# Second attention: score copies of a slot in pairs, sums of squares behind them, query norm ahead of batch 1's keys

**Trace summary.** How to read it: one execution, slowest core, us unless ns; L and a number is a source line. 1 busy time by engine, 2 the same in 40 slices (tenths; PEclk the granted TensorE clock), 3 DMA queues, 4 the chain that set the end, 5 groups by cost and what they waited for, 6 DMA issues and landing times. The chain is left out here.

```text
span 1786.6 us, 35172 instructions
## 1 busy us (share of the span) xinstructions
PE 1562.7 (87%) x11991; PEld 1278.4 (72%) x11991; DVE 1289.9 (72%) x3669; ACT 933.6 (52%) x1732; POOL 887.2 (50%) x770
## 2 busy tenths in 40 slices
PE   5899999999999999689767999999999898865895
PEld 5788888888888888678644666666666666653774
DVE  3288888888888887357457888888888887738545
ACT  2455555555555555224125666666766676622442
POOL 2266644455555440010267667776766676003756
PEclk9999999999999999899888999999999999986897
DMA  4542233322222321620110000001000005034585
GB/s 153 185 107 71 71 85 95 87 70 80 70 70 70 88 62 27 242 77 1 43 50 22 20 20 20 20 20 37 20 20 20 20 20 196 2 142 179 156 147 150
DMA packets 92721, 135.37 MB, mean 76 GB/s; under 512 B 13488, under 2 KB 73424, under 8 KB 91952
## 3 DMA queue, kind: packets, MB, share of 16 engines
q1 hardware_dynamic: 82704, 114.02, 21.3%
q0 software_dynamic: 4368, 11.41, 3.3%
q10 hardware_dynamic: 5520, 8.26, 1.2%
HBM read 107.91 MB, written 33.48 MB: 79 GB/s over the span
## 5 line engine op out<-in xcount | busy, mean ns | idle before, releaser
L528 ACT CAST a_pT_hi<-a_t 125x512 fp32r<-125x512 f32 x336 | 175.3, 595 | 277.1 <-PE a_t L477 277.1
L1439 PEld LDWEIGHTS a_t<-ident,a_probs 112*125 112x125 f32 x1536 | 205.0, 188 | 75.9 <-issue 44.9
L1634 DVE TENSOR_SCALAR_CACHE_REDUCE a_probs<-a_s 112x500 f32<-112x500 f32 (+1 forms) x384 | 246.2, 664 | 9.3 <-PE a_s L1416 5.5
L576 DVE CUSTOM_DVE_ANT_0 a_probs<-a_s,cx_mask_add 128x500 f32<-128x500 f32 x336 | 216.9, 674 | 48.8 <-issue 48.7
L1439 PE MATMUL a_t<-ident,a_probs 112*125 112x112 f32 x1536 | 239.5, 282 | 7.7 <-ACT a_pT L1541 5.5
L589 DVE TENSOR_TENSOR a_pT_lo<-a_t,a_pT_hi 125x512 fp32r<-125x512 f32 x336 | 210.9, 683 | 10.7 <-ACT a_pT_hi L528 10.4
L1549 ACT ACTIVATE a_probs<-a_probs,a_row_min 112x1484 f32<-112x1484 f32 x128 | 197.4, 1542 | 33.2 <-DVE a_row_min L1657 33.2
L1541 ACT COPY a_pT<-a_t 125x448 f32<-125x448 f32 x192 | 102.0, 531 | 169.0 <-PE a_t L1439 169.0
L550 ACT ACTIVATE a_probs<-a_probs,a_row_min 128x1500 f32<-128x1500 f32 x112 | 175.6, 1568 | 16.7 <-DVE a_row_min L581 16.7
L42 POOL TENSOR_TENSOR cx_cT_hi<-cx_rawT,cx_ones 128x1500 fp32r<-128x1500 f32 x16 | 43.0, 2687 | 276.5 <-DMA cx_raw<-in_ctx 276.5
L477 PEld LDWEIGHTS a_t<-ident,a_probs 128*125 128x125 f32 x1344 | 163.5, 187 | 11.3 <-ACT a_probs L550 3.0
(11 more groups left out here) (391 smaller groups left out, 3676.8 us busy)
## 6 DMA issues: line engine op xcount, KB each, us to landing
ew_routed<-in_expert_w SPq DMA_DIRECT2D x4, 3072.0 KB, 23.2
cx_rawT<-in_ctxT SPq DMA_DIRECT2D x16, 750.0 KB
cx_raw<-in_ctx SPq DMA_DIRECT2D x16, 750.0 KB
a_rawT<-in_ctxT SPq DMA_DIRECT2D x16, 750.0 KB, 4.2
y_d<-in_expert_w SPq DMA_DIRECT2D x1, 7552.0 KB, 25.7
y_d<-mx_y SPq DMA_DIRECT2D x59, 128.0 KB, 2.5
cx_q_raw<-q_d SPq DMA_DIRECT2D x16, 448.0 KB, 14.3
c_raw<-o_d SPq DMA_DIRECT2D x4, 1792.0 KB, 9.1
```

Of the source, the lines that this page charges most:

```text
L528: act.copy(pT_hi[unit][:, 4 * f:4 * f + 4, r * RT:(r + 1) * RT], t_ps[f][0:KT, :].rearrange("p (k t) -> p k t", t=RT)).then_inc(turn_hi, 1)
L576: ins = dve.tensor_tensor_reduce(probs[s % 2][:, keys], s_ps[c][:, 0:CK], cx.mask_add[p][:, keys], -SCALE, BIG, ALU.add, ALU.min, part_min ...
L1439: mm = pe.transpose(bank[0:KT, r * TT:(r + 1) * TT], probs[u % 2][:, r, j * KT:(j + 1) * KT], ident[0:TT, 0:TT])
L1634: dve.tensor_scalar(probs[p][:, r, c * CK:c * CK + end], s_ps[0:TT, r, 0:end], -SCALE, BIG, ALU.mult, ALU.min, accum_out=part_min[:, p, r, ...
```

**Timings so far.**

| what | value |
|---|---|
| median of 3 runs | 1789.57 us |
| profiled execution | 1788.38 us, span 1786.6 us |
| busy share of the span | TensorE 87%, VectorE 72%, ScalarE 52%, GpSimd 50% |
| second attention's rounds | from about 927 us to 1570 us of the span |
| granted TensorE clock in 980 to 1540 us | 1.00 |

**Task.**

```python
x = x + tanh(g_xattn[0]) * _L0_xattn_ref(_layernorm(x), ctx_1024, mask, ...)      # first attention
x = x + tanh(g_ffn[0])   * _L0_ffn_ref(_layernorm(x), W1, W2, W3)
x = x + tanh(g_xattn[1]) * _L1_xattn_ref(_layernorm(x), ctx_1024, ...)            # second attention
x = x + tanh(g_ffn[1])   * _L1_ffn_ref(_layernorm(x), router_w, ...)              # experts

def _L1_xattn_ref(x, y, ...):            # x 16x56x256, y 16x1500x128; 16 heads of 16; DCA = 16
    y_dca, y_main = y[:, -DCA:, :], y[:, :-DCA, :]
    kv_dca = (y_dca @ Wkv_dca + bkv_dca).reshape(b, DCA, 2, H, HD)
    k_dca, v_dca = _ln(kv_dca[:, :, 0], kn_dca_w, kn_dca_b), kv_dca[:, :, 1]
    q = _ln((x @ Wq + bq).reshape(b, s1, H, HD), qn_w, qn_b)
    kv = jnp.concatenate([y_main @ Wk + bk, y_main @ Wv + bv], axis=-1).reshape(b, s2, H, 2 * HD)
    k, v = _ln(kv[..., :HD], kn_w, kn_b), kv[..., HD:]
    ctx = _attn(qT, k.transpose(0, 2, 1, 3), v.transpose(0, 2, 1, 3))             # softmax over 1484 keys
    ctx_dca = _attn(qT, k_dca.transpose(0, 2, 1, 3), v_dca.transpose(0, 2, 1, 3)) # softmax over 16 keys
    return (ctx + ctx_dca) @ Wo + bo
```

**Change tried.** In the rounds, the four copies of a score chunk stand in two slots, two copies in each (slots 0 and 1, 4 and 5, 8 and 9), instead of one in each of four slots; the row minimum goes from slot 3 to slot 1, and the second sum of squares from slot 8 to slot 6. Ahead of the rounds, VectorE takes the query norm before the six key tiles of batch entry 1, TensorE and ScalarE turn the queries after two of these tiles instead of six, and the extra keys' projection (TensorE, ScalarE, VectorE) comes behind the first three key tiles and, on TensorE and ScalarE, the turned tokens.

```diff
@@ tensor
-            pe.wait_ge(dca_loaded, 16)
-            for k in range(2):
-                pe.matmul(t_ps[k][:, :], dcaT[:, k * 128:(k + 1) * 128], hw.w[:, 1, :], start=True, stop=True
-                          ).then_inc(dca_made, 1)
...
             turn_tokens(pe, None, xn, xnT, [s_ps[:, 0, :], s_ps[:, 1, :]], ident, xn_ready, xn_turned, xn_kept, xn_kept)
+            pe.wait_ge(dca_loaded, 16)
+            for k in range(2):
+                pe.matmul(t_ps[k][:, :], dcaT[:, k * 128:(k + 1) * 128], hw.w[:, 1, :], start=True, stop=True
+                          ).then_inc(dca_made, 1)
...
-            for pos in range(AHEAD):
+            for pos in range(2):
                 project(1, pos)
             turn_tokens(pe, None, q, qT, [s_ps[:, 0, :], s_ps[:, 1, :]], ident, q_normed, q_turned, q_turn_kept, q_turn_kept)
+            for pos in range(2, AHEAD):
+                project(1, pos)
...
@@ vector
-            for k in range(2):
-                dve.wait_ge(dca_kept_v, k + 1)
-                dve.tensor_tensor(dkv[:, k, HS:2 * HS], t_ps[k][:, HS:2 * HS], hw.bias[:, 1, :], ALU.add).then_inc(dca_kept_k, 1)
...
             for pos in range(3):
                 keep_keys(0, pos)
+            for k in range(2):
+                dve.wait_ge(dca_kept_v, k + 1)
+                dve.tensor_tensor(dkv[:, k, HS:2 * HS], t_ps[k][:, HS:2 * HS], hw.bias[:, 1, :], ALU.add).then_inc(dca_kept_k, 1)
...
             begin_norms(0)
-            for pos in range(AHEAD):
-                keep_keys(1, pos)
             rsqrt(ch, qr, qv, qt1, qt2)
...
                 dve.tensor_tensor(qh, qh, rh.broadcast_to([TT, 4, H1, HD1]), ALU.mult).then_inc(q_normed, 4)
+            for pos in range(AHEAD):
+                keep_keys(1, pos)
             for t in ITERATIONS:
...
-                    if j < 4 and there(t - 1):
-                        negated(t - 1, 2, j)
-                    if j >= 4 and there(t):
-                        negated(t, j // 4 - 1, j % 4)
-                    if j == 3 and there(t - 1):
+                    if j < 2 and there(t - 1):
+                        negated(t - 1, 2, 2 * j)
+                        negated(t - 1, 2, 2 * j + 1)
+                    if j in (4, 5, 8, 9) and there(t):
+                        negated(t, j // 4 - 1, 2 * (j % 4))
+                        negated(t, j // 4 - 1, 2 * (j % 4) + 1)
+                    if j == 1 and there(t - 1):
                         row_minimum(t - 1)
-                    if j == 1 and there(t - 1):
                         extra_minimum(t - 1)
...
-                    if t % 2 == 0 and j in (2, 8) and b < B:
-                        sum_squares(b, (2, 8).index(j))
+                    if t % 2 == 0 and j in (2, 6) and b < B:
+                        sum_squares(b, (2, 6).index(j))
```

More of the change, by code:

```diff
@@ L1564, in square_queries @@
                 act.activation(sq[:, t, :], q[:, t, :], ACT.Square).then_inc(q_squared, 1)
+            for pos in range(3):
+                keep_values(0, pos)
+            turn_tokens(None, act, xn, xnT, [s_ps[:, 0, :], s_ps[:, 1, :]], ident, xn_ready, xn_turned, xn_kept, xn_kept)
             for k in range(2):
@@ L1568, in _ @@
                 act.copy(dkv[:, k, 0:HS], t_ps[k][:, 0:HS]).then_inc(dca_kept_v, 1)
-            for pos in range(3):
-                keep_values(0, pos)
-            turn_tokens(None, act, xn, xnT, [s_ps[:, 0, :], s_ps[:, 1, :]], ident, xn_ready, xn_turned, xn_kept, xn_kept)
             for t in range(NTILE):
@@ L1579, in _ @@
                         hw.q_affine)
+            for pos in range(2, AHEAD):
+                keep_values(1, pos)
             for t in ITERATIONS:
```

**Outcome.** Run time went down by 2.8%.

The kernel after took 1738.83 us (median of 4 runs, 1737.98 to 1742.05) against 1790.0 us for the kernel before on the same chip: ratio 0.9715, 95% interval 0.9697 to 0.9734. That is 51 us faster; the prediction was 1752 us, with a range of 1738 to 1772 us. The profiled execution spans 1737.2 us, 49.4 us less.

A forecast was written before the change was run, and what follows sets the result against it. TensorE was taken as busiest, idling 1.7 us of each 20.1 us round behind VectorE's fourth copy. Rounds 36 us, start 5 us and extra keys 1 us made 42 us, less 4 us for unseen waits: 1752 us, range 1738 to 1772.

The forecast's parts named there:

- this cause: Second attention: each refill of the four score banks waits for VectorE's fourth copy; TensorE idles 1.7 us of a 20.1 us round.
- both terms of the sum: Shorter rounds of the second attention, 36 us, and an earlier start ahead of them, 5 us plus about 1 us.
- the 4 us taken off: Deduction from the 42 us sum for waits not seen.
- one copy in each slot: In the rounds, VectorE's fourth copy is late because single copies stand between key additions that wait for ScalarE (1.33 us idle).
- the first exponential's wait of 1.44 us: In the rounds, the row minimum follows the fourth copy and the first exponential waits 1.44 us for it.
- The rounds' term: In the second attention's rounds, most of 1.7 us idle time goes: 1.2 us a round, times 30 rounds, 36 us.
- The start: Ahead of the rounds, query transposes come some 6 us sooner, worth 5 us; moving the extra keys' projection adds about 1 us.
- Moving the extra keys' projection: Ahead of the rounds, placing this projection behind the first main keys was worth about 1 us.
- The way to the other side: In the rounds, four copies in a row delay the next tile and key addition, losing about 20 us: 1810 us; slower 0.05.

**Why the prediction was right, and what it sized too small.**

**The main cause, shown.** TensorE refilled the four score banks three times a round and waited before two of the refills for VectorE's last copy out of them; in the steady rounds that was 1.43 us a round (35.7 us in 25 rounds), and with the change it is nothing. A pair of rounds went from 39.61 to 36.57 us, and with the new rounds alone, everything ahead of them as before, the kernel took 1746.11 us: 43.6 us of the 51 us. The prediction named this cause, though it had all three refills wait, where the third did not. Its range of 1738 to 1772 us held by a narrow margin: the measured 1738.83 us lies at its lower end, since both terms of the sum came out larger than forecast and the 4 us taken off were not needed.

**Why the last copy was late.** The prediction put it down to one copy in each slot, among key additions that wait for ScalarE. That is one part of two. The larger wait (25.1 of the 35.7 us) came from the 1.22 us sum of squares, with 0.5 us of the norms' start in every second round, that stood ahead of the last chunk's fourth copy. The rows of the kernel before show the odd round: the sum and the two steps of the norms' start, and only then, at 1190.24 us, the copy for which the scores waited 1.29 us.

```profile
1188.52 1.22 DVE L1612 TENSOR_REDUCE a_var<-cw_wo 125x64 f32<-125x1024 f32 x1
1189.77 0.26 DVE L1618 TENSOR_SCALAR a_var<-a_var 125x192 f32<-125x192 f32 x1
1190.07 0.26 DVE L1622 TENSOR_SCALAR a_k_r<-a_var 125x192 int32<-125x192 int32 x1
```

With only these sums moved behind that copy in the kernel before, this wait vanished and the kernel took 1771.37 us, ratio 0.9914. It gained 15 to 18 us and not the whole wait, in part because the sums and the norms' start now stood ahead of VectorE's next copy of a turned tile: TensorE waited 0.59 us in every second round for the bank that this copy frees. With the pairs the copies end early enough for the sums to stand behind them, and this wait does not come. The smaller wait (10.6 us) fits the prediction's account: with pairs for the last chunk alone it was back at 0.4 us a round, and the kernel took 1752.9 us. With three copies early and only the fourth in its old slot the kernel took 1763.33 us, and the scores waited only where a sum of squares stood ahead of that copy (though not everywhere that one did).

**The exponentials.** The prediction also named the first exponential's wait of 1.44 us for the row minimum, without a term for it in the sum. As far as it was put to the test, that wait was not on the path: with the row minimum alone put back two slots ScalarE waited for it again, 13.1 us in 500 us (28.8 us before the change), and the kernel took 1737.36 us, no slower than with the whole change.

**The rounds' term was too small.** It was 1.2 us times 30 rounds, 36 us. Measured from first to last row minimum it was 42.9 us, 1.38 us for each of 31 rounds, and 1.52 us in the steady part. About 0.5 us a round had been kept back of the 1.7 us of idle time, for VectorE's sums and norms that would hold TensorE back in odd rounds. Such a wait came, but not ahead of a weighing as foreseen: it was 0.50 us in one round of two, a key projection behind the key addition, half of what was deducted. The further 4 us taken off were for waits not seen.

**The start was of about the right size, for a part of the reasons.** It was 6 us in the sum; added to the new rounds it gave 7.3 us (1746.11 to 1738.83 us). The query norm came forward as predicted: first transposes at 917.65 instead of 923.92 us, and GpSimd's query pairs as much sooner. The step from there did not hold: the start of the scores was to hang on GpSimd's work, but the first scores came only 1.9 us sooner (928.93 instead of 930.81 us), behind four key projections. The second ones came 6.9 us sooner (935.69 instead of 942.54 us), in part because the two key projections between waited 3.3 instead of 6.9 us for VectorE's key additions. Moving the extra keys' projection, taken as 1 us, gave nothing: VectorE adds the first query's bias at 893.75 us, before the change at 893.70 us, though the blocks ahead of the second attention had ended 0.6 us sooner. With the old rounds the new start gave 3.4 us and an interval that includes none (0.9952 to 1.0007). In its trace 3.6 us were lost again in the two rounds after the first row minimum, where TensorE's granted clock was 0.75 and 0.92 instead of 0.90 and 1.00 and its busy time 36.13 instead of 32.15 us: it ran longer at the lower of its two levels (1.2 and 2.4 GHz). With the new rounds the clock there was 0.90 and 1.00 with either start, and the gain stayed.

**The way to the other side did not come.** Four copies in a row were to hold the next transposed tile and the next key addition back by more than they gain. They cost at most the 0.50 us in one round of two and next to nothing else: TensorE waited 0.4 us in all of the steady 500 us for a tile that VectorE copies.

**What to carry to other kernels.**

When an engine waits for a buffer, look at what stands ahead of the one instruction that frees it, not only at its slot: a 1.2 us sum that nobody needed yet, placed before the last of four copies (in every second round with 0.5 us of other work), made TensorE wait longer (25.1 us in 25 rounds) than the spacing of the copies did (10.6 us). Put the instructions that free a shared buffer together and the others behind them, but check what then stands behind them: with the sums merely moved back, the next copy of the same engine was late. A long wait beside the bottleneck (here ScalarE's for the row minimum) should be counted as worth nothing until a kernel with that wait alone shows otherwise.

**What the runs showed of the hardware.**

VectorE and GpSimd slowed each other in the start, where each read two operands from SBUF. Timelines, first the kernel before, then the kernel after:

```profile
918.45 1.97 POOL L1300 TENSOR_TENSOR a_vk<-a_vk,a_k_r 125x1024 f32<-125x1024 f32 x1
918.67 1.90 DVE L75 TENSOR_TENSOR a_probs<-a_probs 112x128 f32<-112x128 f32 x1
```

```profile
916.18 2.94 DVE L1728 TENSOR_TENSOR a_probs<-a_probs 112x1024 f32<-112x1024 f32 x2
916.59 1.46 POOL L1291 TENSOR_TENSOR a_n<-a_n 125x192 f32<-125x192 f32 x1
...
918.12 1.37 POOL L1292 TENSOR_TENSOR a_n<-a_n,a_consts 125x192 f32<-125x192 f32 x1
```

Before, a VectorE product of 128 columns that began 0.22 us into a GpSimd product lasted 1.90 us, to just after that one ended (920.57 and 920.42); after, earlier by 6.8 us and beside shorter GpSimd steps, the same product took 0.49 us. After, it is GpSimd's steps (0.59 and 0.50 us before) that took 1.46 and 1.37 us beside VectorE's norm. The Trainium skill, "SBUF — State Buffer", section "SBUF: two separate sides", says that VectorE, with two SBUF inputs, and GpSimd take a shared port pair in turn, held for a whole instruction; both pairs of rows here agree with that. In the kernel after the norm took 2.94 instead of 2.36 us for this reason as the rows suggest, and no run took it apart.
